# Fourteen idle products of TensorE left out of a fused two-layer cross-attention kernel

## The chip, the cores and the metric

The kernel runs on all 8 cores of one Trainium2 chip. Each core works on its own 16 sequences of 64 tokens; the cores exchange nothing. The time is that of the slowest core, in microseconds of device time. The profile was taken of one execution; its page shows the slowest core (core 6), and the trace holds all eight.

## The reference

Two cross-attention layers on tokens of width 128. The first attends with 16 heads of 64, the second with one head of 128, first over the context and then over itself.

```python
# layer 0: 16 heads
qn = _ln(q, ln_q_g, ln_q_b); kn = _ln(k, ln_k_g, ln_k_b); vn = _ln(v, ln_v_g, ln_v_b)
attn = einsum('bhte,bhse->bhts', qn@Wq, kn@Wk) + rel_bias[idx]
p = softmax(attn / scale); out = einsum('bhts,bhse->bhte', p, vn@Wv)
x = q + out @ fc_w.T + fc_b
x = x + gelu(_ln(x, ln2_g, ln2_b) @ W1.T + b1) @ W2.T + b2
# layer 1: one head, width 128
norm_X = _layernorm(input_features); norm_F_L = _layernorm(query_feature)
attended = _attention(norm_F_L, norm_X, norm_X, scale)
cross_attended = gelu(attended @ fc1_w.T + fc1_b) @ fc2_w.T + fc2_b
norm_cross = _layernorm(cross_attended)
skip_connect = cross_attended + gamma1 * _attention(norm_cross, norm_cross, norm_cross, scale)
return norm_F_L + gamma2 * skip_connect
```

## The kernel before

A core's 1024 tokens are four groups of 256 (two tiles of 128 tokens each). Every engine's program is one hand-written list of steps, and engines wait for one another only by semaphores. PSUM is eight banks; tables such as `KEYS_AT` or `SELF_AT` say which bank a step of TensorE writes, and the second argument of a step (`gelu_out(9)`, `ot_out(1)`) is the semaphore that says that this bank is free again.

The start: `warm_up` (L564) runs ten products of the identity with itself; `prep_m` (L580) forms the query-key weights from the loads `in_heads_kq`; `transpose_ctx` (L622) and `transpose_x` (L613) turn the normalised tokens; `project_ctx` (L630) is tiny. Then `keys` (L643 to L645) makes the keys, 6 products of 256 columns for each pair of heads; the first of them waits for `kn_lo` (VectorE, L1188) and `m_lo` (VectorE, L1114), and ScalarE and VectorE copy the finished banks out (L965, L1204).

The middle (scores L673, values L660, attention L693, feed-forward L714 and L723) keeps TensorE full and is not touched.

The tail is the second layer on five units (three groups of two tiles, then two single tiles). For each unit: cross scores (L749), softmax on VectorE and ScalarE, `transpose_cross` (L791), `cross_up` (L810, to 4 columns), GELU (ScalarE, L1056), `cross_down` (L820, from 5 rows), statistics and `normalise_c` (VectorE L428, after a power on GpSimd, L1433), `transpose_c` (L829), `c_in` (ScalarE, L1066), `self_scores` (L749), softmax, `transpose_self` (L800, products of 64 by 64), `self_attend` (L838, 64 rows), and `finish` (VectorE, L1342) with the store.

The step that the change removes is `keep_warm(n, at, freed)`, L566 to L570. It waits until a bank is free, and then writes `n` products of the 128x128 identity with itself into it. Nobody reads them: the next step of TensorE writes the same bank again. An fp32 product stands in the trace as two instructions, so three idle products are x6. There are six calls: 3 products ahead of the first keys (L843), and in the tail 3 ahead of `self_scores(1)`, 2 ahead of `cross_down(2)`, 3 ahead of `self_scores(0)`, 2 ahead of `transpose_c(2)` and 1 ahead of `transpose_c(3)` (L886 to L893).

Of the kernel before, what the change touches and what calls it, by code (L numbers as in the profile page):

```python
# [129 lines left out]
def xattn_kernel(nc, xc, heads_kq, heads_vf, cols_in, rows_in, ffn_in, fc1b_in, fc2_in, out):  # L130
    with ExitStack() as ctx:
# [203 lines left out]
        def ctx_out(g):  # L335
            return vn_steps[g], 2

        def xf_out(g):
            return xf_ready[g], 1

        def k_out(n):
            return (k_evac_act, KEYS_ON_ACT.index(n) + 1) if n in KEYS_ON_ACT else (k_evac_dve, KEYS_ON_DVE.index(n) + 1)

        def v_out(v):
            return (v_evac_act, VALUES_ON_ACT.index(v) + 1) if v in VALUES_ON_ACT else (v_evac_dve, VALUES_ON_DVE.index(v) + 1)
# [4 lines left out]
        def s_out(i):  # L350
            return soft_steps[i // 2], i % 2 + 1
# [4 lines left out]
        def gelu_out(i):  # L356
            return gelu_done[i // 2], 2 * (i % 2) + 2
# [191 lines left out]
        def _(pe):  # L549
# [16 lines left out]
            def keep_warm(n, at, freed):  # L566

                to, _ = place(at, freed)
                for _ in range(n):
                    mm(to[:, 0:P], ident[:], ident[:], start=True, stop=True)  # L570
# [14 lines left out]
            def prep_v(q, *freed):  # L585
                pe.wait_ge(vf_loaded, 16)
                for par in range(2):
                    if freed[par]:
                        pe.wait_ge(*freed[par])
                for k in range(HP // 2):  # L590
                    for par in range(2):
                        b, _ = W_AT[q][par]
                        hp = q * HP // 2 + k
                        last = mm(bank[b][:, k * D:(k + 1) * D], half(vf_s, par)[:, 0, hp, :], half(vf_s, par)[:, 1, hp, :],  # L594
                                  start=True, stop=True)
                        if k == HP // 2 - 1:
                            last.then_inc(filled[b], 1)

            def transpose_width(freed):

                to, done = place(WIDTH_AT, freed)
                pe.wait_ge(w_width, 3)
                pe.wait_ge(consts_set, 2)
                transpose(to[:, 0:P], w_wide[:], ident[:]).then_inc(done, 1)

            def transpose_x(g, freed):

                to, done = place(X_AT[g], freed)
                if g == 0:
                    pe.wait_ge(consts_set, 2)  # L610
                for j in range(NJ):
                    pe.wait_ge(x_steps[g], 7 + j)
                    last = transpose(to[:, j * P:(j + 1) * P], xn[:, g % 2, j, :], ident[:])  # L613
                last.then_inc(done, 1)

            def transpose_ctx(g, freed):
                to, done = place(CTX_AT[g], freed)
                if g == 0:
                    pe.wait_ge(consts_set, 2)
                for j in range(NJ):  # L620
                    pe.wait_ge(ctx_steps[g], 7 + j)
                    last = transpose(to[:, j * P:(j + 1) * P], cn_tok[:, g % 2, j, :], ident[:])  # L622
                last.then_inc(done, 1)

            def project_ctx(g, freed):

                to, done = place(XF_AT[g], freed)
                pe.wait_ge(xk_ready[g], 1)
                for j in range(NJ):
                    last = mm(to[:, j * H1:(j + 1) * H1], xk[:, g, j * P:(j + 1) * P], fc1t, start=True, stop=True)  # L630
                last.then_inc(done, 1)

            def keys(g, hp, freed):

                to, done = place(KEYS_AT[g * HP + hp], freed)
                if hp == 0:
                    pe.wait_ge(kn_steps[g], 3)
                if g == 0 and hp % (HP // 2) == 0:
                    for par in range(2):
                        pe.wait_ge(m_steps[2 * hp // HP][par], 2)  # L640
                for par in range(2):
                    dst = to[:, par * GT:(par + 1) * GT]
                    mm(dst, m_lo[:, hp, par, :], kn_hi[:, g, :], start=True, stop=False)  # L643
                    mm(dst, m_hi[:, hp, par, :], kn_lo[:, g, :], start=False, stop=False)  # L644
                    last = mm(dst, m_hi[:, hp, par, :], kn_hi[:, g, :], start=False, stop=True)  # L645
                last.then_inc(done, 1)
# [193 lines left out]
                last.then_inc(done, 1)  # L840

            warm_up(); prep_m(0, None, None); transpose_ctx(0, None); prep_m(1, None, None); project_ctx(0, None)
            transpose_x(0, None); keep_warm(3, KEYS_AT[0], None); keys(0, 0, None); keys(0, 1, m_out(0, 1))  # L843
            keys(0, 2, m_out(0, 0)); keys(0, 3, m_out(1, 1)); keys(0, 4, ctx_out(0)); transpose_ctx(1, k_out(0))
            keys(0, 5, m_out(1, 0)); keys(0, 6, k_out(1)); project_ctx(1, xf_out(0)); transpose_x(1, x_out(0))
            keys(0, 7, k_out(2)); prep_v(1, k_out(3), k_out(4)); prep_v(0, k_out(5), xf_out(1))
            keys(1, 0, ctx_out(1)); transpose_x(2, k_out(7)); keys(1, 1, x_out(1)); transpose_x(3, k_out(6))
            keys(1, 2, k_out(8)); keys(1, 3, x_out(2)); keys(1, 4, k_out(9)); transpose_width(x_out(3))
            keys(1, 5, k_out(10)); keys(1, 6, k_out(11)); keys(1, 7, k_out(12)); transpose_ctx(2, k_out(13))
            scores(2, 0, width_out()); scores(0, 0, k_out(14)); scores(1, 0, k_out(15)); scores(1, 1, w_out(0, 1))  # L850
            scores(0, 1, w_out(1, 1)); scores(2, 1, s_out(0)); values(0, w_out(1, 0)); values(1, s_out(2))
            values(2, ctx_out(2)); values(3, w_out(0, 0)); values(4, s_out(3)); values(5, s_out(1))
            values(6, v_out(0)); values(7, v_out(1)); values(8, s_out(4)); values(9, v_out(2)); values(10, v_out(3))
            values(11, v_out(4)); values(12, s_out(5)); values(13, v_out(5)); values(14, v_out(6))
            values(15, v_out(7)); keys(2, 0, v_out(8)); transpose_ctx(3, v_out(9)); project_ctx(2, v_out(10))
            keys(2, 1, v_out(11)); keys(2, 2, v_out(12)); keys(2, 3, v_out(13)); keys(2, 4, k_out(17))
            keys(2, 5, xf_out(2)); transpose_probs(1, 0, k_out(16)); keys(2, 6, k_out(18))
            transpose_probs(0, 0, v_out(14)); project_ctx(3, v_out(15)); keys(2, 7, k_out(19))
            transpose_probs(0, 1, k_out(20)); centre_ctx(3, k_out(21)); transpose_probs(1, 1, p_out(2))
            scores(3, 0, ctx_out(3)); scores(3, 1, k_out(22)); attend(1, xf_out(3)); attend(0, p_out(0))  # L860
            shift_ctx(3, k_out(23)); values(16, p_out(1)); values(17, xkc_out(3)); values(18, p_out(3))
# [21 lines left out]
            transpose_f(2, cross_probs_out(0)); ffn_down_part(4, (0, 1), h_out(4)); transpose_f(3, h4_out(1))  # L883
            cross_up(0, gelu_out(7)); cross_scores(2, gelu_out(8)); cross_scores(3, down_out(3))
            ffn_down_part(4, (2, 3)); cross_down(0, cross_out(1)); transpose_c(1, f_out(2)); transpose_f(4, f_out(3))
            keep_warm(3, SELF_AT[1], gelu_out(9)); self_scores(1, gelu_out(9)); cross_scores(4, h4_out(0))  # L886
            transpose_cross(2, down_out(4)); transpose_cross(3, cross_exps_out(3))
            transpose_self(1, cross_exps_out(2)); cross_up(2, c_out(1)); cross_up(3, f_out(4))
            self_attend(1, cross_out(0)); transpose_cross(4, cross_exps_out(4))
            keep_warm(2, CD_AT[2], self_exps_out(1)); cross_down(2, self_exps_out(1)); cross_up(4, cross_probs_out(2))  # L890
            cross_down(3, cross_probs_out(3)); transpose_c(0, self_probs_out(1)); cross_down(4, h4_out(2))
            keep_warm(3, SELF_AT[0], cross_probs_out(4)); self_scores(0, cross_probs_out(4))
            keep_warm(2, CN_AT[2], ot_out(1)); transpose_c(2, ot_out(1)); keep_warm(1, CN_AT[3], h4_out(3))  # L893
            transpose_c(3, h4_out(3)); transpose_c(4, h4_out(4)); self_scores(2, cross_out(2))
            self_scores(3, cross_out(3)); self_scores(4, c_out(0)); transpose_self(0, cross_out(4))
            transpose_self(2, self_exps_out(0)); transpose_self(3, c_out(2)); self_attend(0, c_out(3))
            transpose_self(4, c_out(4)); self_attend(2, self_exps_out(2)); self_attend(3, self_exps_out(3))
            self_attend(4, self_probs_out(0))

        @block.scalar  # L900
        def _(act):
# [613 lines left out]
```

## Time and profile before

| | us |
|---|---|
| median of 2 runs | 145.47 (145.31 to 145.63) |
| the profiled execution | 145.89 |
| its span, core 6 (slowest) | 144.0 |
| spans of the other cores | 139.2, 143.4, 140.9, 141.2, 139.2, 141.2, 139.6 (cores 0 to 5, 7) |

| engine of core 6 | busy us | share | instructions |
|---|---|---|---|
| TensorE products | 134.9 | 94% | 1219 |
| TensorE weight loads | 107.5 | 75% | 1219 |
| VectorE | 114.1 | 79% | 308 |
| ScalarE | 87.2 | 61% | 185 |
| GpSimd | 66.2 | 46% | 87 |

The chain that ended last runs over TensorE for 84% of the span. The page's row of the granted TensorE clock (in tenths of full speed, 40 slices of the span):

```profile
PE   4759999999999999999999999999999999899990
PEclk9985799999999999999999999999999999999698
```

A busy TensorE is not one at its peak: the ends of products are modelled, and a product at the lower clock counts as busy for longer. In a row of the timeline stand the start, the length from the first start to the last end, engine, line, operation, tiles, and the idle time before with what ended it.

### The profile page before, as it was taken

How to read it: one execution, taken by the hardware profiler on the slowest of the kernel's cores; microseconds unless marked ns; L12 is line 12 of the kernel's file. 1: busy time of each engine (PE TensorE's matmuls, PEld its weight loads, DVE VectorE, ACT ScalarE, POOL GpSimd, SP SyncE). 2: the span in 40 equal slices, each digit the busy share in tenths (PEclk: the TensorE clock that was granted, in tenths of full speed). 3: DMA queues.
4: the chain of work that ended last, by engine and by line, in shares of the span. 5: the costliest groups of instructions: out<-in, count | busy, mean ns of one | idle time of the engine just before them, and what ended most of it. 6: DMA issues, size and time to landing. Idle time of an engine off the chain costs nothing.

```text
span 144.0 us, 4143 instructions; the slowest of 8 cores (139.2 to 144.0 us)
## 1 busy us (share of the span) xinstructions
PE 134.9 (94%) x1219; PEld 107.5 (75%) x1219; DVE 114.1 (79%) x308; ACT 87.2 (61%) x185; POOL 66.2 (46%) x87
## 2 busy tenths in 40 slices
PE   4759999999999999999999999999999999899990
PEld 4749999973566898764799645869988978657870
DVE  0457957999999989898888599979969567988672
ACT  3066397549479793038461107994568997997750
POOL 6375459930195194025205068150485333656640
PEclk9985799999999999999999999999999999999698
DMA  4799800000000000000000000000000000001003
GB/s 83 193 289 325 283 12 2 2 5 0 0 0 7 0 0 5 0 0 5 0 2 0 7 0 0 0 5 0 5 0 2 5 0 2 0 7 36 0 5 109
DMA packets 2966, 5.02 MB, mean 35 GB/s; under 512 B 381, under 2 KB 1410, under 8 KB 2946
## 3 DMA queue, kind: packets, MB, share of 16 engines
q1 hardware_dynamic: 2946, 4.77, 11.6%
q8 instruction: 11, 0.18, 0.5%
q14 instruction: 9, 0.07, 0.2%
HBM read 4.24 MB, written 0.52 MB: 33 GB/s over the span
## 4 chain that ended last, share of the span: by engine, by line
PE 84%; DMA 5%; issue 3%; DVE 2%; ACT 2%; SPq 1%; DVEq 0%; ACTq 0%
PE bank L660 14%; PE bank L693 10%; PE bank L673 10%; PE bank L643 6%; DMA hid<-in_heads_kq 5%; PE bank L645 5%; PE bank L644 5%; PE bank L683 5%; PE bank L714 5%; PE bank L723 4%; PE bank L570 3%; PE bank L749 2%; PE bank L820 1%; PE bank L580 1%; PE bank L594 1%
## 5 line engine op out<-in xcount | busy, mean ns | idle before, releaser
L643 PE MATMUL bank<-kn_hi,m_lo 128*128 128x256 f32 x64 | 19.6, 306 | 0.2 <-DVE kbuf L1204 0.2
L973 ACT ACTIVATE vbuf<-bank 128x512 f32<-128x512 f32 x20 | 11.9, 597 | 12.5 <-PE bank L660 12.0
L423 POOL TENSOR_TENSOR prob<-prob,b_rcp 128x1024 f32<-128x1024 f32 x6 | 11.3, 1905 | 17.6 <-DVE b_rcp L1239 17.6
L644 PE MATMUL bank<-kn_lo,m_hi 128*128 128x256 f32 x64 | 18.4, 287 | 0.0
L645 PE MATMUL bank<-kn_hi,m_hi 128*128 128x256 f32 x64 | 18.3, 287 | 0.0
L693 PEld LDWEIGHTS bank<-vbuf,probT 128*64 128x64 f32 x256 | 14.1, 137 | 1.6 <-issue 1.5
L693 PE MATMUL bank<-vbuf,probT 128*64 128x128 f32 x256 | 15.0, 274 | 0.0
L673 PE MATMUL bank<-kbuf,qn 128*64 128x512 f32 x64 | 14.9, 597 | 0.0
L965 ACT ACTIVATE kbuf<-bank 128x512 f32<-128x512 f32 x17 | 10.1, 601 | 7.5 <-PE bank L645 6.9
L418 POOL TENSOR_TENSOR prob<-prob,b_mx 128x1024 f32<-128x1024 f32 x5 | 9.5, 1914 | 9.6 <-DVE b_mx L1231 9.6
L977 ACT ACTIVATE prob<-prob 128x1024 f32<-128x1024 f32 x8 | 8.4, 1056 | 8.2 <-DVE prob L418 7.6
L643 PEld LDWEIGHTS bank<-kn_hi,m_lo 128*128 128x128 f32 x64 | 12.6, 197 | 0.9 <-issue 0.8
L660 PE MATMUL bank<-vfc_hi,vn_hi 128*64 128x512 f16 x64 | 12.8, 379 | 0.0
L660 PE MATMUL bank<-vfc_hi,vn_lo 128*64 128x512 f16 x64 | 12.8, 379 | 0.0
L660 PE MATMUL bank<-vfc_lo,vn_hi 128*64 128x512 f16 x64 | 12.8, 379 | 0.0
L644 PEld LDWEIGHTS bank<-kn_lo,m_hi 128*128 128x128 f32 x64 | 12.6, 197 | 0.0
L645 PEld LDWEIGHTS bank<-kn_hi,m_hi 128*128 128x128 f32 x64 | 12.5, 195 | 0.0
L1226 DVE TENSOR_TENSOR prob<-bank,cols 128x512 f32<-128x512 f32 x16 | 10.9, 687 | 2.0 <-PE bank L673 2.0
L1204 DVE COPY kbuf<-bank 128x512 f32<-128x512 f32 x15 | 9.8, 678 | 2.4 <-PE bank L645 2.4
L1231 DVE TENSOR_REDUCE b_mx<-prob 128x16 f32<-128x1024 f32 x8 | 9.7, 1212 | 0.3
L1235 DVE TENSOR_REDUCE b_sum<-prob 128x16 f32<-128x1024 f32 x8 | 9.5, 1203 | 0.1
L673 PEld LDWEIGHTS bank<-kbuf,qn 128*64 128x64 f32 x64 | 4.6, 136 | 6.5 <-issue 6.0
(177 smaller groups left out, 334.9 us busy)
## 6 DMA issues: line engine op xcount, KB each, us to landing
xcs<-in_xc SPq DMA_DIRECT2D x4, 256.0 KB, 9.6
hid<-in_heads_kq SPq DMA_DIRECT2D x2, 512.0 KB, 6.8
hid<-in_heads_vf SPq DMA_DIRECT2D x1, 1024.0 KB, 10.8
rows<-in_rows SPq DMA_DIRECT2D x1, 512.0 KB, 11.9
ffn<-in_ffn SPq DMA_DIRECT2D x1, 512.0 KB, 12.7
out<-hid SPq DMA_DIRECT2D x3, 128.0 KB, 2.2
out<-hid SPq DMA_DIRECT2D x2, 64.0 KB, 1.7
cols<-in_cols SPq DMA_DIRECT2D x1, 43.0 KB, 6.3
```

The lines of the kernel that those rows point to most:

```text
L423: engine.tensor_tensor(prob[:, t % PROBS], prob[:, t % PROBS], b_rcp[:, t, :].unsqueeze(2).to_broadcast((P, H, SEQ)), ALU.mult).then_inc(s ...
L643: mm(dst, m_lo[:, hp, par, :], kn_hi[:, g, :], start=True, stop=False)
L644: mm(dst, m_hi[:, hp, par, :], kn_lo[:, g, :], start=False, stop=False)
L645: last = mm(dst, m_hi[:, hp, par, :], kn_hi[:, g, :], start=False, stop=True)
L660: last = mm(half(to, par), left[:, g, at:at + SEQ], right[:, n * HP // 2:(n + 1) * HP // 2, par, :], start=(k == 0), stop=(k == 2))
L673: last = mm(half(to, par), qn[:, g, at:at + SEQ], kbuf[:, g % 2, n * HP:(n + 1) * HP, at:at + SEQ], start=True, stop=True)
L693: last = mm(half(to, par)[:, 0:D], probT[:, t % 2, hp, par * SEQ:(par + 1) * SEQ], vbuf[:, (2 * t + par) % VRING, hp, :], start=(hp == 0), ...
L965: activation(kbuf[:, g % 2, 2 * hp:2 * hp + 2, :], from_.rearrange("p (a t) -> p a t", a=2), ACT.Copy).then_inc(k_evac_act, 1)
L973: activation(vbuf[:, s % VRING, n * HP // 2:(n + 1) * HP // 2, :], by_head(from_), ACT.Copy).then_inc(v_evac_act, 1)
L1204: nc.vector.tensor_copy(kbuf[:, g % 2, 2 * hp:2 * hp + 2, :], from_.rearrange("p (a t) -> p a t", a=2))\
L1226: tt(prob[:, t % PROBS, n * HP:(n + 1) * HP, :], from_.rearrange("p (h s) -> p h s", s=SEQ), relb.unsqueeze(1).to_broadcast((P, HP, SEQ)), ...
L1231: nc.vector.tensor_reduce(b_mx[:, t, :], prob[:, t % PROBS], AX_X, ALU.max).then_inc(soft_steps[t], 1)
```

## The change

All six calls of `keep_warm` are left out, 14 products (28 instructions in the trace). Nothing else differs: the other steps, their order, their banks and their waits are those of before. The function itself stays and is not called.

```diff
-            transpose_x(0, None); keep_warm(3, KEYS_AT[0], None); keys(0, 0, None); keys(0, 1, m_out(0, 1))
+            transpose_x(0, None); keys(0, 0, None); keys(0, 1, m_out(0, 1)); keys(0, 2, m_out(0, 0))
...
-            keep_warm(3, SELF_AT[1], gelu_out(9)); self_scores(1, gelu_out(9)); cross_scores(4, h4_out(0))
+            self_scores(1, gelu_out(9)); cross_scores(4, h4_out(0)); transpose_cross(2, down_out(4))
...
-            keep_warm(2, CD_AT[2], self_exps_out(1)); cross_down(2, self_exps_out(1)); cross_up(4, cross_probs_out(2))
+            cross_down(2, self_exps_out(1)); cross_up(4, cross_probs_out(2)); cross_down(3, cross_probs_out(3))
...
-            keep_warm(3, SELF_AT[0], cross_probs_out(4)); self_scores(0, cross_probs_out(4))
-            keep_warm(2, CN_AT[2], ot_out(1)); transpose_c(2, ot_out(1)); keep_warm(1, CN_AT[3], h4_out(3))
-            transpose_c(3, h4_out(3)); transpose_c(4, h4_out(4)); self_scores(2, cross_out(2))
+            transpose_c(0, self_probs_out(1)); cross_down(4, h4_out(2)); self_scores(0, cross_probs_out(4))
+            transpose_c(2, ot_out(1)); transpose_c(3, h4_out(3)); transpose_c(4, h4_out(4))
```

On TensorE at the start, the program (before against after) reads as follows; L613 is the transpose of the tokens, L643 the first keys.

```order
 L630 MATMUL bank<-cols,xk 128x4 x2
 L613 MATMUL bank<-ident,xn 128x128 x2
-L570 MATMUL bank<-ident 128x128 x3
 L643 MATMUL bank<-kn_hi,m_lo 128x256
 L644 MATMUL bank<-kn_lo,m_hi 128x256
```

The first keys now follow the transposes directly. On TensorE in the tail, from the last `cross_down` (L820) to `self_scores` of units 2 to 4 (the second L749):

```order
 L829 MATMUL bank<-ident,normed 128x128 x2
 L820 MATMUL bank<-fc2t,h 128x128
-L570 MATMUL bank<-ident 128x128 x3
 L749 MATMUL bank<-transposed 64x64 x4
-L570 MATMUL bank<-ident 128x128 x2
-L829 MATMUL bank<-ident,normed 128x128 x2
-L570 MATMUL bank<-ident 128x128
-L829 MATMUL bank<-ident,normed 128x128 x2
+L829 MATMUL bank<-ident,normed 128x128 x4
 L749 MATMUL bank<-transposed 64x64 x8
 L800 MATMUL bank<-ident,small_exp 64x64 x10
```

Six idle products are gone from between four scores and four transposes; the order of the others is unchanged.

## Rows read from the trace of the kernel before

**Rows 1.** All cores: span and mean granted TensorE clock.

```profile
core 0: 139.2 us, clock 0.997
core 1: 143.4 us, clock 0.976
core 5: 141.2 us, clock 1.000
core 6: 144.0 us, clock 0.960
```

**Rows 2.** Windows of core 6, start: length, busy (instructions) by engine, granted clock, DMA.

```profile
8.00:10.00 2.00, 1.06 (x15) 0.70 (x12) 1.28 (x6) 1.46 (x4) 1.44 (x4) 0.92 0.95 301
12.00:14.00 2.00, 2.00 (x12) 1.77 (x11) 1.28 (x6) 1.48 (x4) 1.17 (x2) 0.50 1.02 341
```

**Rows 3.** Timeline of core 6 at the first keys, TensorE and VectorE.

```profile
12.03 0.39 DVE L1188 TENSOR_TENSOR kn_lo<-kn,kn_hi 128x256 fp32r<-128x256 f32 x1
...
13.68 1.49 PE L570 MATMUL bank<-ident 128*128 128x128 f32 x6
...
14.82 0.56 PE L643 MATMUL bank<-kn_hi,m_lo 128*128 128x256 f32 x1
...
15.18 0.41 PE L644 MATMUL bank<-kn_lo,m_hi 128*128 128x256 f32 x1
...
15.40 0.41 PE L645 MATMUL bank<-kn_hi,m_hi 128*128 128x256 f32 x1
```

**Rows 4.** Timeline of core 6, TensorE alone, after the clock had risen.

```profile
16.61 0.28 PE L645 MATMUL bank<-kn_hi,m_hi 128*128 128x256 f32 x1
16.72 0.28 PE L643 MATMUL bank<-kn_hi,m_lo 128*128 128x256 f32 x1
```

**Rows 5.** Timeline of core 5 (full clock) at its first keys, TensorE.

```profile
11.59 0.83 PE L570 MATMUL bank<-ident 128*128 128x128 f32 x6
13.08 0.36 PE L643 MATMUL bank<-kn_hi,m_lo 128*128 128x256 f32 x1 [0.66 <-DVE kn_lo L1188]
```

**Rows 6.** Timeline of core 0 (full clock), TensorE in the tail.

```profile
119.51 0.90 PE L570 MATMUL bank<-ident 128*128 128x128 f32 x6
120.43 0.45 PE L749 MATMUL bank<-transposed 128*64 128x64 f32 x8
...
124.93 0.67 PE L570 MATMUL bank<-ident 128*128 128x128 f32 x4
125.59 0.68 PE L820 MATMUL bank<-fc2t,h 5*128 5x128 f32 x4
...
127.71 0.94 PE L570 MATMUL bank<-ident 128*128 128x128 f32 x6
128.57 0.45 PE L749 MATMUL bank<-transposed 128*64 128x64 f32 x8
...
131.62 0.61 PE L749 MATMUL bank<-transposed 128*64 128x64 f32 x12
```

**Rows 7.** Timeline of core 0, ScalarE: c_in(0), which self_scores(0) waits for.

```profile
127.85 0.56 ACT L1066 ACTIVATE transposed<-bank,cols 128x256 f32<-128x256 f32 x1
```

**Rows 8.** Timeline of core 6, TensorE in the tail; the clock fell within the first row.

```profile
132.13 1.29 PE L570 MATMUL bank<-ident 128*128 128x128 f32 x6
133.35 0.70 PE L749 MATMUL bank<-transposed 128*64 128x64 f32 x8
...
136.44 1.13 PE L749 MATMUL bank<-transposed 128*64 128x64 f32 x16
```

**Rows 9.** Windows of core 6, TensorE alone: length, busy (instructions), granted clock, DMA.

```profile
129.30:132.50 3.20, 3.20 (x20) 1.00 0.14 41
132.50:136.00 3.50, 3.50 (x23) 0.51 0.00 0
136.00:140.50 4.50, 4.28 (x67) 1.00 0.01 4
```

**Rows 10.** The same of core 0 over its tail; then L570 alone.

```profile
121.50:124.90 3.40, 3.01 (x28) 1.00 0.03 7
124.90:127.70 2.80, 2.80 (x17) 1.00 0.16 47
127.70:131.60 3.90, 3.31 (x25) 1.00 0.00 0
131.60:135.70 4.10, 3.88 (x65) 1.00 0.02 4
...
127.70:131.60 3.90, 2.10 (x12) 1.00 0.00 0
```

More of the change, by code:

```diff
@@ L842, in _ @@
             warm_up(); prep_m(0, None, None); transpose_ctx(0, None); prep_m(1, None, None); project_ctx(0, None)
-            transpose_x(0, None); keep_warm(3, KEYS_AT[0], None); keys(0, 0, None); keys(0, 1, m_out(0, 1))
-            keys(0, 2, m_out(0, 0)); keys(0, 3, m_out(1, 1)); keys(0, 4, ctx_out(0)); transpose_ctx(1, k_out(0))
-            keys(0, 5, m_out(1, 0)); keys(0, 6, k_out(1)); project_ctx(1, xf_out(0)); transpose_x(1, x_out(0))
-            keys(0, 7, k_out(2)); prep_v(1, k_out(3), k_out(4)); prep_v(0, k_out(5), xf_out(1))
@@ L847, in _ @@
[L847 to L856, printed above, removed]
@@ L857, in _ @@
-            keys(2, 5, xf_out(2)); transpose_probs(1, 0, k_out(16)); keys(2, 6, k_out(18))
-            transpose_probs(0, 0, v_out(14)); project_ctx(3, v_out(15)); keys(2, 7, k_out(19))
+            transpose_x(0, None); keys(0, 0, None); keys(0, 1, m_out(0, 1)); keys(0, 2, m_out(0, 0))
+            keys(0, 3, m_out(1, 1)); keys(0, 4, ctx_out(0)); transpose_ctx(1, k_out(0)); keys(0, 5, m_out(1, 0))
+            keys(0, 6, k_out(1)); project_ctx(1, xf_out(0)); transpose_x(1, x_out(0)); keys(0, 7, k_out(2))
@@ new lines, in _ @@
+            prep_v(1, k_out(3), k_out(4)); prep_v(0, k_out(5), xf_out(1)); keys(1, 0, ctx_out(1))
+            transpose_x(2, k_out(7)); keys(1, 1, x_out(1)); transpose_x(3, k_out(6)); keys(1, 2, k_out(8))
+            keys(1, 3, x_out(2)); keys(1, 4, k_out(9)); transpose_width(x_out(3)); keys(1, 5, k_out(10))
+            keys(1, 6, k_out(11)); keys(1, 7, k_out(12)); transpose_ctx(2, k_out(13)); scores(2, 0, width_out())
+            scores(0, 0, k_out(14)); scores(1, 0, k_out(15)); scores(1, 1, w_out(0, 1)); scores(0, 1, w_out(1, 1))
@@ new lines, in _ @@
+            scores(2, 1, s_out(0)); values(0, w_out(1, 0)); values(1, s_out(2)); values(2, ctx_out(2))
+            values(3, w_out(0, 0)); values(4, s_out(3)); values(5, s_out(1)); values(6, v_out(0)); values(7, v_out(1))
+            values(8, s_out(4)); values(9, v_out(2)); values(10, v_out(3)); values(11, v_out(4)); values(12, s_out(5))
+            values(13, v_out(5)); values(14, v_out(6)); values(15, v_out(7)); keys(2, 0, v_out(8))
+            transpose_ctx(3, v_out(9)); project_ctx(2, v_out(10)); keys(2, 1, v_out(11)); keys(2, 2, v_out(12))
@@ L859, in _ @@
+            keys(2, 3, v_out(13)); keys(2, 4, k_out(17)); keys(2, 5, xf_out(2)); transpose_probs(1, 0, k_out(16))
+            keys(2, 6, k_out(18)); transpose_probs(0, 0, v_out(14)); project_ctx(3, v_out(15)); keys(2, 7, k_out(19))
             transpose_probs(0, 1, k_out(20)); centre_ctx(3, k_out(21)); transpose_probs(1, 1, p_out(2))
@@ L885, in _ @@
             ffn_down_part(4, (2, 3)); cross_down(0, cross_out(1)); transpose_c(1, f_out(2)); transpose_f(4, f_out(3))
-            keep_warm(3, SELF_AT[1], gelu_out(9)); self_scores(1, gelu_out(9)); cross_scores(4, h4_out(0))
-            transpose_cross(2, down_out(4)); transpose_cross(3, cross_exps_out(3))
-            transpose_self(1, cross_exps_out(2)); cross_up(2, c_out(1)); cross_up(3, f_out(4))
-            self_attend(1, cross_out(0)); transpose_cross(4, cross_exps_out(4))
-            keep_warm(2, CD_AT[2], self_exps_out(1)); cross_down(2, self_exps_out(1)); cross_up(4, cross_probs_out(2))
@@ L891, in _ @@
-            cross_down(3, cross_probs_out(3)); transpose_c(0, self_probs_out(1)); cross_down(4, h4_out(2))
-            keep_warm(3, SELF_AT[0], cross_probs_out(4)); self_scores(0, cross_probs_out(4))
-            keep_warm(2, CN_AT[2], ot_out(1)); transpose_c(2, ot_out(1)); keep_warm(1, CN_AT[3], h4_out(3))
-            transpose_c(3, h4_out(3)); transpose_c(4, h4_out(4)); self_scores(2, cross_out(2))
-            self_scores(3, cross_out(3)); self_scores(4, c_out(0)); transpose_self(0, cross_out(4))
@@ L896, in _ @@
-            transpose_self(2, self_exps_out(0)); transpose_self(3, c_out(2)); self_attend(0, c_out(3))
-            transpose_self(4, c_out(4)); self_attend(2, self_exps_out(2)); self_attend(3, self_exps_out(3))
-            self_attend(4, self_probs_out(0))
+            self_scores(1, gelu_out(9)); cross_scores(4, h4_out(0)); transpose_cross(2, down_out(4))
+            transpose_cross(3, cross_exps_out(3)); transpose_self(1, cross_exps_out(2)); cross_up(2, c_out(1))
+            cross_up(3, f_out(4)); self_attend(1, cross_out(0)); transpose_cross(4, cross_exps_out(4))
@@ new lines, in _ @@
+            cross_down(2, self_exps_out(1)); cross_up(4, cross_probs_out(2)); cross_down(3, cross_probs_out(3))
+            transpose_c(0, self_probs_out(1)); cross_down(4, h4_out(2)); self_scores(0, cross_probs_out(4))
+            transpose_c(2, ot_out(1)); transpose_c(3, h4_out(3)); transpose_c(4, h4_out(4))
+            self_scores(2, cross_out(2)); self_scores(3, cross_out(3)); self_scores(4, c_out(0))
+            transpose_self(0, cross_out(4)); transpose_self(2, self_exps_out(0)); transpose_self(3, c_out(2))
@@ L900, in _ @@
+            self_attend(0, c_out(3)); transpose_self(4, c_out(4)); self_attend(2, self_exps_out(2))
+            self_attend(3, self_exps_out(3)); self_attend(4, self_probs_out(0))
         @block.scalar
```

## The prediction

> **What bounds the kernel now.** I read the view of all cores first. The time is that of the slowest core, and the cores are not alike: core 6 needs 144.0 us at a mean granted clock of 0.960 and core 1 143.4 at 0.976, while core 0 needs 139.2 at 0.997 [rows 1]. The reader is to see that the two slow cores are the two with a lowered clock. So the question is not what fourteen products cost, but what they do to the clock of the slowest core.
>
> The windows of core 6 say where its clock was low. At the start it is 0.92 between 8 and 10 us and 0.50, which is the lower of the two levels (1.2 against 2.4 GHz), between 12 and 14; TensorE had been busy for only 1.06 of the 2 us before it fell, waiting for a load [rows 2]. In the tail it is 0.51 from 132.5 to 136.0 [rows 9]. There the engine had not been idle at all: 3.20 of 3.20 us busy just before, with 20 instructions, and yet it fell. Core 0 ran the same instructions and stayed at 1.00 throughout [rows 10]. So the tail as it stands is at the brink: the same work sometimes holds the clock and sometimes doesn't, depending on where the fall would be decided.
>
> The Trainium skill (page "TensorE: Matmul & The Clock Gate", Part 1, on the clock gate) says that TensorE falls to its lower level after an idle stretch, which this tail does not have. By that rule, taking idle products out would cost nothing here, and the result would be that of the first rival below. The trace disagrees: core 6 fell while busy.
>
> **The start.** Three idle products go. On core 6 they run at the lower clock, from 13.68 until the first key product at 14.82 [rows 3]. What the keys wait for had been there since 12.03 + 0.39 = 12.42, so nothing but the queue holds them: the keys start 1.14 us sooner. But they start at the lower clock. A key product takes 15.40 - 15.18 = 0.22 us there [rows 3], and 16.72 - 16.61 = 0.11 after the clock has risen at about 16.5 [rows 4]. TensorE stays busy either way, so I let the clock rise at the same moment; 1.14 us of work at half speed are worth 0.57 us. Gain on core 6: 0.57.
>
> On cores at full clock the three are in a gap: on core 5 they end at 12.42, and the first key starts at 13.08 after a wait of 0.66 for VectorE [rows 5]. There they cost nothing and their removal gains nothing; but they were most of what the engine did in that time. If the clock now falls there, the keys run at half speed for as long as a fall lasts. The one in the tail of core 6 lasts about 3.4 us (0.51 over 3.5 us [rows 9]); keys at half speed for that long cost 1.7 us. Core 5 would then stand at 141.2 + 1.7 = 142.9, near core 6, which goes to 144.05 - 0.57 = 143.5. So the start gains at most 0.57 on the slowest core, and may give some of it back.
>
> **The tail, while the clock stays up.** Each group of idle products fills a gap. On core 0 `self_scores(0)` starts at 128.57; it needs `c_in(0)`, which ends at 127.85 + 0.56 = 128.41 [rows 6, 7]. The idle products in front of it, begun at 127.71, hide in that wait. The groups at 119.51 and 124.93 end when their followers start, at 120.43 and 125.59 [rows 6], and in the same way stand ahead of steps that wait for ScalarE (`c_in(1)` and the GELU). Removing them from a warm core gains nothing; their cover is the work of ScalarE and VectorE, which stays.
>
> **The tail, where the clock is down now.** From the group at 132.13 to `self_scores(2)` at 136.44 core 6 needs 4.31 us [rows 8]; core 0 needs 131.62 - 127.71 = 3.91 for the same [rows 6]. So the low stretch costs 0.40 us, because idle products at half speed outlast their gaps (six take 133.35 - 132.13 = 1.22 us against 0.86). Without them this 0.40 would be won, if no more of the tail ran at the lower clock.
>
> **What the clock will do.** This is the term that decides, and I choose here. In the tail the idle products are the only ones that use the full 128x128 array without waiting for anybody; their neighbours have 5 rows (L820), 4 columns (L810), or 64 by 64 (L800, L838). In the window of core 0 from 127.7 to 131.6, 12 of 25 instructions and 2.10 of 3.31 us of busy time are idle products [rows 10]. With the idle products present two of eight cores fell. With them out, the engine's activity is lower from the first group on, on every core. I expect the clock of nearly every core to fall within a few microseconds after the place of the first group (119.51 on core 0), and not to rise again before the end, since what follows is thinner still. Core 6 rose again at 136 after a stretch filled by idle products [rows 8, 9]; the new kernel has none.
>
> **What it costs.** A full record takes 1.22/6 = 0.20 us at the lower clock instead of 0.86/6 = 0.14 with its wait, and 0.11 between key products at full clock [rows 4, 6, 8]; I take 0.10 extra for each. Eight records of `self_scores` take 0.70 instead of 0.45 [rows 6, 8]: 0.03 extra each. For L838, whose products come in pairs on two halves of the array, I put half of a full record, 0.05; this is an estimate. Take a fall at about 121.5 on core 0's scale, 2 us after the first group:
> - 121.5 to 124.9, 28 records [rows 10]: ten full ones (+1.0), eight small ones (+0.25), and eight of `self_attend` at 0.05 (+0.4), the rest ahead of the fall: +1.65. Of that, the idle 3.40 - 3.01 = 0.39 and the vanished group of 125.59 - 124.93 = 0.66 take up 1.05. Left: +0.6.
> - 124.9 to 127.7: 13 records that are not idle ones, over 127.71 - 125.59 = 2.12 us. At 0.11 they need 1.4, at 0.21 2.8: +0.7.
> - 127.7 to 131.6: the chain runs over VectorE and GpSimd; TensorE adds only the longer time to its hand-overs, three times some 0.1. I take +0.2.
> - 131.6 to 135.7, 65 records: 24 of L838 at 0.05 and 40 small ones at 0.03 make +2.4, most of it in waits for ScalarE at first; from `self_attend(0)` on it is all on the path. I take +0.7.
>
> Sum +2.2 us on a core that falls early, in place of +0.40 today. The lower bound is 0 (it does not fall); the upper one, with nothing hidden, is 1.65 + 1.3 + 0.8 + 2.4 = 6.1. I take 2.2 since TensorE does wait in the tail between groups.
>
> **The sum.** Core 6: 144.05 - 0.57 - 0.40 + 2.2 = 145.3. Core 5 with a fall at its keys: 142.9 + 2.2 = 145.1. With eight cores some other may have the worst of both, so I keep 145.3. The profiled execution was 145.89 for a span of 144.05, so 1.84 lies around it: 147.1. That execution was 0.42 above the median of the runs; against the median I say **146.8 us**, 0.9% slower than 145.47.
>
> **Rivals.**
> 1. *The clock does not mind* (the page's rule). Then only the queue time counts: -0.57 at the start, -0.40 in the tail: 145.47 - 0.97 = 144.5, faster than before. For it: no idle stretch is long. Against it: core 6 fell while fully busy [rows 9]. It decides if no core but the present two has a lowered clock in the tail. Chance 0.10.
> 2. *The lower clock is worth little*: the fall comes late, or the rise soon, and the price is about what the start gives back. 145.6. For it: the present fall costs just 0.40. Chance 0.15.
> 3. *TensorE becomes the bound of the whole tail*: the fall comes at or before the first group, little of the extra is hidden, say 4.0 of the 6.1, and a fall at the keys costs its 1.7 on the slowest core instead of the gain of 0.57. With 4.0 and no gain or loss at the start: 145.47 - 0.40 + 4.0 = 149.1. For it: the windows of 121.5 to 127.7 are 5.8 of 6.2 us busy at full clock already [rows 10]. Chance 0.20.
>
> The forecast itself (146.0 to 148.2) has 0.55. The range of 80% reaches from 145.0 to 149.0: it cuts off rival 1 and the upper half of rival 3. About 2% is what a measurement of this kernel can tell from no change: that is under 142.6 or over 148.4. Faster 0.01, same 0.79, slower 0.20.
>
> **What would show it.** In the new profile: the first keys follow the transposes directly, and on a core with a low clock they start about 1.1 us sooner after its loads. The granted clock is 0.50 in the tail of most cores, from about 17 us before the end on, with no rise. `cross_down`, `transpose_c` and `self_attend` show spacings of about 0.21 us for full records. The distance from the first L749 of the self-attention to the end grows by about 2 us. If the clock stays at 1.00 in the tails, the step on the clock is wrong and rival 1 holds; if it falls and the tail grows by under 1 us or over 3, the price is wrong. If the slowest core is one whose clock fell at the first keys, the start gave back its gain.

## The result and the profile after

| | before | after |
|---|---|---|
| median | 146.05 us (18 runs) | 147.97 us (19 runs) |
| ratio of the undisturbed runs | | 1.0098, 95% interval 1.0067 to 1.013 |
| profiled execution | 145.89 us | 146.93 us |
| spans of the cores | 139.2 to 144.0 us | 141.5 to 145.0 us |

The kernel is 1% slower; the forecast was 0.9%. By the bound of 2% that is within no change, but it is clear of the noise. Executions in which one die took over 1% longer than the other at a lower clock, or that lay over 1.5% above the fastest of their kernel, are called disturbed and stay out of the ratio, and the profiled one of the changed kernel is one of them (its dies took 143.8 and 142.1 us), so the profile of an undisturbed execution stands beside it further down.

The low clock is not a matter of this one profile. In none of the 27 recorded executions of the changed kernel did any of the eight cores have a mean granted clock above 0.964. In 51 recorded executions of the kernel before, 348 of 408 cores stood at 0.98 or above.

Four cores of the changed kernel, span and mean granted clock; [rows 1] is the counterpart:

```profile
core 0: 144.5 us, clock 0.937
core 1: 145.0 us, clock 0.931
...
core 5: 141.5 us, clock 0.947
core 6: 142.6 us, clock 0.963
```

Before, a clock of 0.960 was the worst of eight; now 0.963, on core 6, is the best. On core 1 two low stretches make it up. The windows of core 1, the slowest (TensorE alone: length, busy with instructions, granted clock, DMA), around its first keys and then from the tail on; the counterparts are [rows 2] and [rows 9, 10]:

```profile
9.10:11.80 2.70, 1.26 (x14) 1.00 1.00 306
12.50:15.90 3.40, 3.40 (x18) 0.50 1.01 295
...
121.60:125.00 3.40, 2.14 (x24) 1.00 0.02 5
125.00:128.50 3.50, 3.49 (x21) 0.52 0.01 2
...
135.40:138.80 3.40, 3.40 (x46) 0.50 0.00 0
138.80:142.00 3.20, 1.19 (x23) 1.00 0.28 78
```

The first fall comes at its keys: TensorE was busy 1.26 of 2.70 us where the idle products had been, and then the keys run at the lower level. The timeline of core 1 there:

```profile
9.94 0.42 PE L613 MATMUL bank<-ident,xn 128*128 128x128 f32 x2
11.83 0.35 PE L643 MATMUL bank<-kn_hi,m_lo 128*128 128x256 f32 x1 [1.48 <-DVE kn_lo L1184]
...
12.50 0.41 PE L645 MATMUL bank<-kn_hi,m_hi 128*128 128x256 f32 x1
12.71 0.41 PE L643 MATMUL bank<-kn_hi,m_lo 128*128 128x256 f32 x1
```

TensorE now stands idle for 1.48 us ahead of the keys, and from 12.50 on they are 0.21 us apart, as at the lower level before [rows 3]. Cores 2 and 4 show the same. The second fall is that of the tail. The timeline of core 1, counterpart of [rows 6, 8]:

```profile
122.60 0.45 PE L749 MATMUL bank<-transposed 128*64 128x64 f32 x8 [0.80 <-ACT transposed L1062]
...
127.88 1.22 PE L820 MATMUL bank<-fc2t,h 5*128 5x128 f32 x4
...
131.90 0.69 PE L749 MATMUL bank<-transposed 128*64 128x64 f32 x8 [0.22 <-ACT transposed L1062]
...
135.49 1.26 PE L749 MATMUL bank<-transposed 128*64 128x64 f32 x16
...
138.91 1.08 PE L838 MATMUL bank<-normed,hid 64*64 64x128 f32 x16
```

The first group of idle products is gone, and `self_scores(1)` still starts only when ScalarE has finished (0.80 us of idle time): nothing was won there. Four records of `cross_down` take 1.22 us, where core 0 took 0.68 before [rows 6]. From `self_scores(1)` to `self_scores(0)` it is 131.90 - 122.60 = 9.30 us (before, core 0: 128.57 - 120.43 = 8.14), to `self_scores(2)` 12.89 (11.19), to the end of the last product 17.39 (15.29).

Below, "tail" is that last length, from the start of `self_scores(1)` to the end of TensorE's last product, read on all eight cores of each profile. Before: 15.25 to 15.31 us on six cores, 15.68 and 15.90 on the two whose clock fell, 15.41 on average. After: 16.27 to 17.46, 16.83 on average.

Not all tails are like that of core 1. The windows of core 0 of the changed kernel:

```profile
126.40:129.80 3.40, 3.34 (x24) 0.50 0.02 7
129.80:133.20 3.40, 2.62 (x20) 1.00 0.14 39
133.20:136.60 3.40, 2.14 (x18) 0.51 0.00 0
```

Its clock rises again in the middle, without any idle product, and its tail is 16.27 us. Four of the eight cores (0, 2, 4, 7) do this.

### The profile page after: what moved, and what is told of

Its sections match the earlier page's. It is cut to its first block, busy times and chain, and to the rows that moved or that the text cites. A ratio compares the mean times of both kernels' runs of the same rounds, so it can differ in the third digit from the quotient of the medians.

```text
span 144.5 us, 4082 instructions; the slowest of 8 cores (141.5 to 145.0 us)
## 1 busy us (share of the span) xinstructions
PE 132.6 (92%) x1191; PEld 104.8 (73%) x1191; DVE 114.6 (79%) x308; ACT 87.4 (61%) x185; POOL 65.9 (46%) x87
## 4 chain that ended last, share of the span: by engine, by line
PE 83%; DMA 6%; issue 3%; DVE 2%; ACT 1%; POOL 1%; SPq 1%; DVEq 0%; ACTq 0%; POOLq 0%
PE bank L660 14%; PE bank L693 10%; PE bank L673 10%; PE bank L643 6%; DMA hid<-in_heads_kq 6%; PE bank L644 5%; PE bank L645 5%; PE bank L683 5%; PE bank L714 5%; PE bank L723 4%; PE bank L810 2%; PE bank L838 2%; PE bank L800 2%; PE bank L749 1%; PE bank L580 1%
## 5 line engine op out<-in xcount | busy, mean ns | idle before, releaser
L643 PE MATMUL bank<-kn_hi,m_lo 128*128 128x256 f32 x64 | 19.9, 310 | 0.2 <-DVE kbuf L1200 0.2
L643 PEld LDWEIGHTS bank<-kn_hi,m_lo 128*128 128x128 f32 x64 | 12.9, 201 | 0.9 <-issue 0.8
```

## Experiments

The theory: the fourteen products cost and gain next to nothing as work; they hold TensorE's clock, and the tail at the lower level costs about 2 us. The rivals: queue time alone counts; or the start alone makes the loss; or the lower clock is nearly hidden. Each table entry is the median over the runs of that kernel against the median of the kernel before on the same chip. Where a ratio stands without an interval, none is on record, and it is that of the two medians.

| run | what differs from before | us | before | tails, us |
|---|---|---|---|---|
| e1_start | 3 out at the first keys | 145.47 | 145.56 | 15.22 to 15.29 |
| e2_tail | 11 out in the tail | 145.76 | 145.56 | 15.99 to 17.89 |
| e3_rows | all 14 with 5 rows | 149.09 | 145.56 | 17.67 to 20.62 |
| e4_more | 12 more at the start, 1 in the tail | 143.94 | 145.56 | 15.35 to 15.96 |
| e5_after_again | the changed kernel | 146.56 | 145.29 | 16.23 to 18.55 |
| e6_late_tail | last 6 of the tail out | 145.14 | 145.29 | 15.78 to 16.93 |
| e7_hold_start | 12 more at the start | 143.76 | 145.29 | 15.17 to 15.79 |
| e8_hold_start_no_tail | 12 more at the start, 11 out in the tail | 145.66 | 145.29 | 15.84 to 18.00 |
| e10_early_tail | first 5 of the tail out | 146.09 | 145.62 | 15.20 to 16.51 |
| e9_hold_both | 12 more at the start, 2 in the tail | 143.62 | 145.62 | 15.28 to 16.59 |

### The start alone

```diff
-            transpose_x(0, None); keep_warm(3, KEYS_AT[0], None); keys(0, 0, None); keys(0, 1, m_out(0, 1))
+            transpose_x(0, None); keys(0, 0, None); keys(0, 1, m_out(0, 1))
```

> Only the three idle products ahead of the first keys are left out; the eleven of the tail stay. The theory (the clock decides, the queue time does not): on some cores the granted clock falls at the first keys and stays at 0.50 for about 3.4 us, so that they come 1.7 us later to the weights step (L604 at 26.2 to 27 us where it was at 24.7); the slowest core gains at most 0.57. Together the time of the slowest core changes by -0.6 to +0.4 us (ratio 0.996 to 1.003). The tails look like those of the kernel before (PE from the first self_scores to its last product 15.3 us, 15.7 where the clock falls for once). The rival (queue time alone counts): -0.57 us and no core with a low clock at its first keys that did not have it already.

Ratio 1.0032, interval 0.9977 to 1.0087: no difference that can be told, though the upper end would be most of the loss. The profile has the fall at the first keys that the theory expects; core 4, windows of TensorE:

```profile
8.90:12.30 3.40, 2.08 (x23) 1.00 1.00 309
12.30:15.80 3.50, 3.29 (x15) 0.51 0.99 304
```

Its keys start at 12.51 and the weights step (L604) at 27.07, 14.56 us later. A core that stays at full clock and waits for nothing needs 12.84 to 13.16 in the kernel before, so the fall costs 1.4 to 1.7 us against such a core. But a core can need as long with its clock up. Core 3 of the kernel before never left 1.00 and took 14.49 us, since the weights step waited for a late `w_wide` of VectorE:

```profile
26.31 0.30 PE L604 MATMUL bank<-ident,w_wide 128*128 128x128 f32 x1 [1.48 <-DVE w_wide L1131]
```

On such a core a fall at the keys could be hidden in large part, and no run separates the two. Cores 5 and 6 of this run, and core 3, waited there in the same way (14.48, 14.48 and 14.66 us). Cores 5 and 6 were slow in a second way, which the theory did not foresee: right after that wait their clock fell, at about 28 us, and from the weights step to the tail they needed 1.5 us more than the others (97.6 against 96.1). Core 6, windows of TensorE:

```profile
24.50:27.90 3.40, 1.73 (x13) 1.00 0.00 0
27.90:31.30 3.40, 3.40 (x16) 0.50 0.02 5
```

The slowest core was this one, at 143.4. That this fall has to do with the three products, which stood 15 us earlier, is not shown. The tails of all eight are 15.22 to 15.29. In the time, the start alone wins no 0.57 that can be seen, and that it makes the loss is not shown either.

### The tail alone

```diff
-            keep_warm(3, SELF_AT[1], gelu_out(9)); self_scores(1, gelu_out(9)); cross_scores(4, h4_out(0))
+            self_scores(1, gelu_out(9)); cross_scores(4, h4_out(0))
...
-            keep_warm(2, CD_AT[2], self_exps_out(1)); cross_down(2, self_exps_out(1)); cross_up(4, cross_probs_out(2))
+            cross_down(2, self_exps_out(1)); cross_up(4, cross_probs_out(2))
...
-            keep_warm(3, SELF_AT[0], cross_probs_out(4)); self_scores(0, cross_probs_out(4))
-            keep_warm(2, CN_AT[2], ot_out(1)); transpose_c(2, ot_out(1)); keep_warm(1, CN_AT[3], h4_out(3))
+            self_scores(0, cross_probs_out(4))
+            transpose_c(2, ot_out(1));
```

> Only the eleven idle products of the tail are left out; the three ahead of the first keys stay. The theory: the clock of every core falls 2 to 4 us after the place of the first group, and from the first self_scores to the last product TensorE needs 16.3 to 17.5 us instead of 15.3 to 15.7; the slowest core gains nothing at the start. Time +1.3 to +2.0 us (ratio 1.009 to 1.014), the whole of what the changed kernel loses. The rival (the start does it): the tail costs under 0.5 us and the ratio is under 1.004.

Half right. The clock fell in every tail, and the tails grew to 15.99 to 17.89 us, a little wider than the 16.3 to 17.5 expected. Core 1 fell just as `self_scores(1)` began, at 120.35, and stayed low until 0.8 us before its last product; its windows of TensorE:

```profile
117.00:120.30 3.30, 2.59 (x25) 1.00 0.01 2
120.40:123.80 3.40, 3.31 (x27) 0.50 0.02 5
...
130.00:137.30 7.30, 5.93 (x64) 0.50 0.01 2
```

But the time did not follow: ratio 0.9991, interval 0.9962 to 1.002, where I had expected 1.009 to 1.014. The expectation was wrong, and the spans say how: this core, with a tail of 17.89 us, ends at 141.8, since its start was early. The slowest cores of the profile, 143.0 and 142.8, have tails of 17.38 and 16.43. The time is that of the slowest core, and a tail is charged in full only on a core that is also late. The two runs together, +0.3% and -0.1%, do not make 1%, though the upper ends of their intervals would. Either the parts interact, or the chips differ, or the start alone costs more than its ratio says.

### The same products with five rows

```diff
-                    mm(to[:, 0:P], ident[:], ident[:], start=True, stop=True)
+                    mm(to[:, 0:P], ident[0:5, :], ident[0:5, :], start=True, stop=True)
```

> All fourteen idle products are there, but each uses only 5 rows of the array instead of 128 (nothing that is read depends on them); they take the same time in the queue. If it is mere occupation of TensorE that holds the clock, nothing changes: ratio 0.997 to 1.003 and clocks as before. If it is the use of the array, which is my step on thin neighbours, the clocks fall as in the changed kernel (every core in the tail), and the idle products, still in the queue at half speed, cost besides: +1.4 to +2.6 us (ratio 1.010 to 1.018).

The clock fell in the tails of all eight cores with every idle product in place. Core 3 (the slowest, 149.5 us), windows of TensorE:

```profile
9.80:19.90 10.10, 10.08 (x51) 0.50 0.73 246
122.00:125.60 3.60, 3.60 (x33) 1.00 0.01 2
125.80:132.00 6.20, 6.15 (x42) 0.50 0.01 4
```

It is busy 3.60 of 3.60 us just before the fall. So it is not occupation that holds the clock, and not the number of products either. What differs is the rows of the array in use, 5 against 128; the columns were not tried. The other executions say the same: in the fastest of the six (145.50 us) the eight clocks were 0.939 to 0.963, and in none of the six was any core above 0.963.

What it costs in time is open. The six executions took 145.50 and 148.2 to 151.4 us, and no ratio is on record; the distance of the medians, 3.5 us, is more than the 2.6 that I had given as the most, and this core was low for 10 us at its start as well. The tails are clearer: 17.67 to 18.03 us on seven cores and 20.62 on this one, 18.13 on average, against 16.79 with the products out. That fits products that hold nothing and still stand in the queue. This is the strongest result against the first rival, and against the rule of the Trainium skill that stood beside it (page "TensorE: Matmul & The Clock Gate", Part 1), that a fall follows an idle stretch: none preceded this fall.

### The changed kernel again, on the chip of its variants

> The changed kernel again, beside the three that follow and the kernel before on one chip, since its parts alone gave 1.0032 (start) and 0.9991 (tail), which do not add up to 1.0098. If the parts interact (the core that is late from the start is, with the three products present, one whose tail is cheap; without them other cores are late too, among them some whose tail is dear), the changed kernel is again at 1.007 to 1.013. If the first result was the chip's, it comes out at 0.999 to 1.005.

146.56 against 145.29, a ratio of 1.0087; all six executions, 145.51 to 147.23, lie above the median of before. So the loss is there on this chip too. The two parts alone ran on another one, on which the changed kernel did not run: that the parts interact is the likeliest reading, and this run supports it without settling it. The three latest cores of this profile:

```profile
core 1: 143.3 us, clock 0.933
...
core 5: 144.8 us, clock 0.941
core 6: 144.3 us, clock 0.947
```

The two slowest, 5 and 6, are those whose clock fell at the keys (15.87 and 14.62 us from the first key to the weights step, against 12.85 on core 0; the low stretch of core 5 was 6.8 us long), and their tails are 17.08 and 17.01, not the short ones of 16.2 to 16.6.

### The start held, with and without the tail's products

To charge the tail on the slowest core, the start has to be alike on all. Two more groups of six idle products, in the two waits of TensorE for its loads, do that:

```diff
-            warm_up(); prep_m(0, None, None); transpose_ctx(0, None); prep_m(1, None, None); project_ctx(0, None)
+            warm_up(); keep_warm(6, KEYS_AT[0], None); prep_m(0, None, None); transpose_ctx(0, None)
+            keep_warm(6, KEYS_AT[0], None); prep_m(1, None, None); project_ctx(0, None)
```

> The kernel before with six more idle products in each of TensorE's two waits for the loads ahead of the first keys; the tail is as before (the product added there in the fastest variant is absent). If the start is what made that variant 1.15% faster, nearly all of it is here too: ratio 0.987 to 0.991, and no core has a low clock between 9 and 17 us. If the product in the tail did it, 0.996 to 1.000.

143.76 against 145.29, a ratio of 0.9895. The six executions (143.59 to 143.93) lie below ten of the eleven of the kernel before (144.99 to 146.07; the eleventh took 142.82). No core has a low clock around its keys; all eight take 12.86 to 13.15 us from the first key to the weights step (12.84 to 14.49 before). Core 1, timeline of TensorE:

```profile
6.31 1.84 PE L570 MATMUL bank<-ident 128*128 128x128 f32 x12
8.08 1.16 PE L580 MATMUL bank<-hid 64*128 64x128 f32 x16
...
9.45 1.50 PE L570 MATMUL bank<-ident 128*128 128x128 f32 x12
10.88 1.16 PE L580 MATMUL bank<-hid 64*128 64x128 f32 x16
```

`prep_m` takes 1.16 us both times, where core 6 before took 2.08 for its second. The same kernel with the eleven products of the tail left out (the diff of the tail alone, on top of this one):

> The same start with the twelve more idle products (and the three ahead of the keys), and none in the tail. With a start that is alike on every core, the slowest core is the one with the dearest tail, so the price of the tail stands alone. The theory: 16.3 to 17.9 us from the first self_scores to the last product against 15.3, so that the slowest core is 1.8 to 2.4 us later than with the held start and the whole tail: ratio to the kernel before 1.001 to 1.007. The rival (the low clock in the tail is nearly hidden, as the tail alone gave 0.9991): 0.987 to 0.993, as with the tail in place.

145.66, that is 1.90 us more than with the tail's products, inside the 1.8 to 2.4 of the theory, and the executions do not overlap (144.78 to 145.93 against 143.59 to 143.93). All cores but one stand between 142.0 and 142.8 us; the slowest, core 2, has the dearest tail (18.00 us) and the low clock throughout:

```profile
119.00:122.30 3.30, 2.58 (x27) 1.00 0.02 5
122.50:128.00 5.50, 5.26 (x36) 0.50 0.00 1
...
134.00:139.40 5.40, 4.97 (x56) 0.50 0.01 3
```

This is the price of the tail by itself, 1.90 us. In five of the six executions the slowest core had a clock of 0.938, the same as this one's. That in the run of the tail alone the price was covered by cores late from the start fits the spans there, and was not tried by itself.

### Which products of the tail

Without the last three groups:

```diff
-            keep_warm(3, SELF_AT[0], cross_probs_out(4)); self_scores(0, cross_probs_out(4))
-            keep_warm(2, CN_AT[2], ot_out(1)); transpose_c(2, ot_out(1)); keep_warm(1, CN_AT[3], h4_out(3))
+            self_scores(0, cross_probs_out(4))
+            transpose_c(2, ot_out(1));
```

> Only the last three groups of the tail are left out (3 ahead of self_scores(0), 2 and 1 ahead of transpose_c(2) and (3)); those ahead of the first keys, of self_scores(1) and of cross_down(2) stay. The theory (the clock falls where the array is little used, about where products are taken out): the falls in the tails come 4 us later than without any, 8 to 11 us after the first group, and from the first self_scores to the last product TensorE needs 15.9 to 16.6 us. Ratio 0.998 to 1.004. The rival (a fall anywhere costs the same): 16.4 to 17.9 us as with all eleven out.

145.14 against 145.29; the six executions took 143.90 to 147.94, so the time tells nothing. The falls come late, as expected; core 0, with `self_scores(1)` at 119.93:

```profile
125.00:129.00 4.00, 2.74 (x21) 1.00 0.11 33
129.20:135.80 6.60, 5.95 (x62) 0.50 0.01 2
```

Tails of 15.78 to 16.93 us, 16.50 on average, a little over the 15.9 to 16.6 expected. The mirror, without the first two groups:

```diff
-            keep_warm(3, SELF_AT[1], gelu_out(9)); self_scores(1, gelu_out(9)); cross_scores(4, h4_out(0))
+            self_scores(1, gelu_out(9)); cross_scores(4, h4_out(0))
...
-            keep_warm(2, CD_AT[2], self_exps_out(1)); cross_down(2, self_exps_out(1)); cross_up(4, cross_probs_out(2))
+            cross_down(2, self_exps_out(1)); cross_up(4, cross_probs_out(2))
```

> The mirror of the run without the last three groups: here the first two of the tail are left out (3 ahead of self_scores(1), 2 ahead of cross_down(2)) and the last six products stay. The theory (the clock falls soon after the place where products are missing): the falls come 2 to 4 us after the place of the first group, as with all eleven out, but the late products let it rise again, so that from the first self_scores to the last product TensorE needs 15.8 to 16.8 us; since the six late products run at the lower clock ahead of work that is ready, they may cost up to 0.4 of it. Ratio 0.998 to 1.006. The rival (only the number of idle products counts, five against six): the same falls as without the last three groups, 8 to 11 us after the first group.

Ratio 0.9954, interval 0.9908 to 1.0, while the plain medians stand the other way (146.09 against 145.62): the time is unclear. The clock is not; core 1, with `self_scores(1)` at 121.79:

```profile
119.20:122.60 3.40, 2.31 (x21) 1.00 0.00 0
122.80:126.00 3.20, 3.20 (x23) 0.50 0.02 5
126.20:129.40 3.20, 3.08 (x24) 1.00 0.14 41
129.60:132.80 3.20, 3.20 (x21) 0.50 0.00 0
133.00:137.00 4.00, 3.84 (x64) 1.00 0.02 4
```

It falls where the first group is missing, falls once more in the middle, and is up again for the end, with a tail of 15.55 us; over the cores 15.20 to 16.51, 15.60 on average, less than the 15.8 to 16.8 expected. So the eleven are not worth the same. Against the average tail of 15.41 us before, leaving out the first five costs 0.2 us, the last six 1.1, and all eleven 1.4 (16.79). The late six, which protect the dense end, do most of it. In the time neither half can be told, but at this start all eleven cannot either.

### Versions that beat both kernels

The first try had the held start and one more product ahead of `cross_down(2)` (`keep_warm(3, CD_AT[2], ...)` in place of 2):

> More idle products than before: three (six instructions of 0.11 us each would be three; here six products, 0.66 to 1.3 us) in each of TensorE's two waits for the loads ahead of the first keys, and one more ahead of cross_down(2). The theory: the cores that fell while waiting for the loads hold their clock, which is worth up to 2.4 us for the slowest core (0.85 in the keys, about 1 in the weights step before them), and the single fall in the tail becomes rarer (0.40): -0.8 to -2.0 us (ratio 0.986 to 0.995). The rival (the slow cores are slow since their loads land late): -0.3 to +0.6 us, since six products are in the way of a load that lands early.

143.94 against 145.56: ratio 0.9885, interval 0.9858 to 0.9912. The held start makes it: without the product in the tail the ratio was 0.9895, which cannot be told from this. The last one has the held start and two more in the tail:

```diff
-            cross_down(3, cross_probs_out(3)); transpose_c(0, self_probs_out(1)); cross_down(4, h4_out(2))
+            cross_down(3, cross_probs_out(3)); keep_warm(1, CN_AT[0], self_probs_out(1))
+            transpose_c(0, self_probs_out(1)); keep_warm(1, CD_AT[4], h4_out(2)); cross_down(4, h4_out(2))
```

> The start held with twelve more idle products, as in the run at about 0.99, and in the tail one more ahead of transpose_c(0) and one ahead of cross_down(4), where three of eight cores still fell once. If these hold the clock there (no core with a low stretch ahead of its last 5 us), the slowest core wins the 0.5 us that a single fall costs, less up to 0.2 for two products in the queue: ratio 0.984 to 0.989. If the two products delay the chain by what they save, 0.988 to 0.993.

143.62 against 145.62: ratio 0.9885, interval 0.986 to 0.9909, the fastest of all in time but within the noise of the other two. Six cores have a tail of 15.28 or 15.29 us and no fall. Two have 16.58 and 16.59, and fell later, at the end of the tail (135.5 us), where a fall costs 1.3 us: the fall was moved to a dearer place, not removed. Three of its cores, the latest (2) and one of the two that fell (5) among them:

```profile
core 2: 141.9 us, clock 0.997
...
core 5: 141.6 us, clock 0.988
...
core 7: 140.7 us, clock 1.000
```

The eight ends lie within 1.6 us (140.3 to 141.9), against 4.8 before.

## Why the prediction was right, and where it was not

- *The clock decides, not the fourteen products.* Right, and shown by the five-row products: they stand in the queue in the same places, and the clock is low all the same, in every recorded execution. The step that called the neighbours thin stands.
- *The start gains 0.57 us on a core that is low already.* Right in size. Core 0 of the changed kernel has the state that core 6 had; from the start of its second `prep_m` at 10.87 to the weights step at 28.59 it needs 17.72 us, core 6 before needed 28.70 - 10.34 = 18.36. That is 0.64 less. In the span it gave 0.1, as the load had landed half a microsecond later.
- *Cores at full clock may fall at the keys, for 1.7 us.* The fall happened, on three of eight cores in the first profile and two in the second. The price was read against a core that waits for nothing: on the three it was 1.4 to 1.8 us over the 12.84 to 13.16 of such cores and 0.1 over the 14.49 of the core that waited for `w_wide`. The wait for VectorE at the weights step was missing from the prediction.
- *Nearly every core falls within a few microseconds after the first group.* Right: seven of eight, 1.7 to 2.8 us after `self_scores(1)`; core 6 only at 6.3.
- *And it does not rise again before the end.* Wrong. Half of the cores rose once in between, as the windows of core 0 show, and all rose near the last products. The reason that I gave, that what follows is thinner still, did not hold for the stretch with `cross_down` and the transposes. Those cores pay 1.0 to 1.3 us and not 2.2. It hardly touched the time, since others stayed low.
- *The price, +2.2 us.* Right for a core that stays low. Core 1 against core 0 of before: +1.16 to `self_scores(0)` (predicted 1.3), +1.70 to `self_scores(2)` (1.5), +2.10 to the end (2.2). Measured alone on the slowest core: 1.90. Not an upper end: core 1 of the second profile paid 3.3 (18.55), and was still only the third latest of its eight. The upper bound of 6.1 in the prediction is loosely added; its stretch from 124.9 to 127.7 gives 1.4 and not 1.3, and its 0.8 has no working.
- *The sum.* Spans of 145.3 and 145.1 were predicted for the two kinds of slow core, and the slowest had 145.0. That this profile comes so near is luck in part. Core 1 against core 5 of before, the core that the prediction took for this kind: the weights step starts 0.22 us later (26.46, 26.24), not 1.7, since its keys began 1.25 us sooner; the middle is the same; the tail is 2.14 longer; and after the last product it needs 5.00 us where core 5 needed 3.56, as its last stores took longer. The stores, core 5 of before and core 1 of the changed kernel:

```profile
137.37 2.32 SPq L543 DMA_DIRECT2D out<-hid  x4
...
139.76 3.71 SPq L543 DMA_DIRECT2D out<-hid  x4
```

  No term of the sum stood for these 1.4 us, and why they took longer is not known. Core 0, the kind of core 6, had 144.5 instead of 145.3: its tail cost 0.6 more than core 6's, not 1.8. In the second profile both terms of the other kind are there: its slowest core, 144.8, fell at the keys (weights step at 28.48) and has a tail of 17.08. The two predicted sums lay 0.2 apart, so the number did not depend on which of them came true. The median of 147.97 is 1.2 above the forecast of 146.8 (145.3 + 1.84 - 0.42 is 146.7, to be exact), of which 0.6 is the median of before, which moved from 145.47 to 146.05 with more runs; the ratio is what was forecast.
- *Additivity was assumed without being said.* The sum took the start's and the tail's terms as if on one core. The parts alone came out at 1.0032 and 0.9991, the whole at 1.0098 and 1.0087. A slow tail costs nothing on a core that is early enough. Held alike at the start, the tail costs 1.90 us; with the start of before it cannot be seen. What makes the changed kernel's own start let the price through is open. Cores that fell at the keys include some with dear tails (17.39, 17.08, 17.01), but also cheap ones (16.60, 16.33); and of the cores that were low while waiting for their loads, core 0 of the changed kernel has a cheap tail (16.27) and core 3 of the five-row run the dearest of all (20.62).
- Rival 1 (the clock does not mind) is out by the five-row run and by the falls in every tail; rival 2 by the ratio (1.0067 at least) and the price of 1.90 us. Of rival 3, the fall at the keys came true and the dear tail of 4 us did not.

## What to carry to other kernels

On a kernel whose time is that of the slowest of eight cores, look at the granted clock of each core before asking what an instruction costs: idle products in gaps that are waited out anyway are free, and taking them out can cost 2 us in the work behind them. Weigh such products by what they use of the array, not by the time that they fill. And judge parts of a change on the slowest core: a part whose price could not be seen in the time (0.9991) cost 1.90 us once the start was held alike on all cores. And when a sum meets the slowest core's span, take that span apart as well, down to the stores.

## What the runs showed that I had not expected

- An engine that is busy without a break can lose its clock: 3.60 of 3.60 us busy, then 0.50, where the idle products had 5 rows.
- The clock can fall in the first part as well: two of eight cores of the run of the start fell at 28 us, after a wait for VectorE, and lost 1.5 us.
- A core can be late with its clock up. In 6 of 51 recorded executions of the kernel before, the slowest core had a clock of 0.999 or 1.000 and a span of 144.0 to 144.6 us; what held it is not known.
- Twelve idle products while waiting for the loads, which are in the way of an early load, make the kernel about 1.1% faster; the spans fit that the cores with early loads were not those that set the time.
- Where a fall comes matters as much as whether it comes: a single one of about 3.4 us costs 0.4 to 0.6 us in the thin middle of the tail, 1.3 near its end, and 1.4 to 1.8 at the keys against a core that waits for nothing.
